# Attention over 512-query groups: logits computed with keys on partitions, the softmax shift and the row sums carried by row 0 of the contraction

**Profiler page.** The page is one execution under the profiler, slowest core; times in us unless marked ns, Lnnn a source line. Parts: engine busy times, 40 slices in busy tenths (PEclk is TensorE's granted clock), DMA queues, the critical chain, the costliest instruction groups (busy, mean ns, idle before and its releaser), DMA issues.

```text
span 266.2 us, 5780 instructions
## 1 busy us (share of the span) xinstructions
PE 227.9 (86%) x1374; PEld 177.3 (67%) x1375; DVE 156.7 (59%) x591; ACT 145.0 (54%) x383; POOL 106.6 (40%) x183
## 2 busy tenths in 40 slices
PE   6989999999999999999999999944099698897920
PEld 5868666777776777776776675443098697796920
DVE  2376544759768859768568567155502556676820
ACT  2336575586686586686666665423004566776800
POOL 3840020320830730730701703520750647777770
PEclk9999999999999999999999999985559979999975
DMA  4999970011200211200211200100226535555300
GB/s 120 301 334 382 308 160 4 1 39 43 80 0 1 80 39 39 80 0 4 80 39 39 83 0 21 61 0 0 83 80 164 141 90 152 171 133 148 105 4 0
DMA packets 18810, 24.03 MB, mean 90 GB/s; under 512 B 4593, under 2 KB 14068, under 8 KB 18788
## 3 DMA queue, kind: packets, MB, share of 16 engines
q1 hardware_dynamic: 14724, 12.22, 16.9%
q0 software_dynamic: 4064, 11.56, 12.4%
HBM read 10.12 MB, written 12.01 MB: 83 GB/s over the span
## 4 chain that ended last, share of the span: by engine, by line
PE 75%; issue 7%; DVE 4%; ACT 3%; DMA 3%; POOL 3%; SPq 1%; POOLq 1%; ACTq 0%; DVEq 0%
PE ps_u L997 20%; PE ps_s L972 17%; PE ps_t L984 10%; PE ps_s L1126 7%; PE ps_t L1135 7%; PE ps_m L1009 2%; PE ps_m L935 2%; PE ps_m L1027 2%; POOL expert_rows L454 2%; PE ps_s L943 1%; DMA wv_sb<-in_L_attn_Wv 1%; PE ps_m L1021 1%; PE ps_m L1118 1%; ACT pay L768 1%; PE ps_m L928 1%
## 5 line engine op out<-in xcount | busy, mean ns | idle before, releaser
L997 PE MATMUL ps_u<-probsT,values 128*128 128x512 f32 x128 | 65.7, 599 | 0.7 <-ACT probsT L815 0.7
L972 PE MATMUL ps_s<-keysT,qT 128*128 128x512 f32 (+1 forms) x192 | 54.3, 419 | 1.6 <-DVE keysT L530 1.1
L454 POOL DMA_INDIRECT expert_rows<-pay,position x32 | 32.2, 1007 | 50.8 <-DVE scan L676 36.6
L815 ACT COPY probsT<-ps_t 128x512 f32<-128x512 f32 x56 | 31.9, 585 | 33.5 <-PE ps_t L984 33.4
L484 POOL DMA_INDIRECT out<-probs x39 | 38.3, 982 | 24.4 <-ACT probs L899 13.5
L806 ACT ACTIVATE probs<-ps_s,neg_max 128x1024 f32<-128x1024 f32 x32 | 35.8, 1118 | 20.8 <-DVE neg_max L555 10.5
L555 DVE TENSOR_REDUCE neg_max<-ps_s 128x1 f32<-128x1024 f32 x32 | 39.1, 1224 | 12.4 <-PE ps_s L972 11.5
L972 PEld LDWEIGHTS ps_s<-keysT,qT 128*128 128x128 f32 x192 | 34.9, 188 | 13.9 <-issue 5.3
L984 PEld LDWEIGHTS ps_t<-ident,probs 128*128 128x128 f32 x256 | 30.8, 140 | 14.8 <-issue 8.1
L984 PE MATMUL ps_t<-ident,probs 128*128 128x128 f32 x256 | 37.2, 273 | 0.0
L907 ACT ACTIVATE probs<-ps_s,probs 128x128 f32<-128x128 f32 x78 | 24.4, 364 | 8.3 <-PE ps_s L1126 5.9
(11 more groups left out here) (112 smaller groups left out, 294.3 us busy)
## 6 DMA issues: line engine op xcount, KB each, us to landing
probs<-expert_rows SPq DMA_DIRECT2D x39, 130.0 KB, 2.3
expert_rows<-pad_rows POOLq DMA_DIRECT2D x1, 2600.0 KB, 21.1
expert_rows<-pad_rows POOLq DMA_DIRECT2D x1, 2470.0 KB, 12.0
values<-xn SPq DMA_DIRECT2D x8, 256.0 KB, 2.3
w_sb<-in_L_ffn_w SPq DMA_DIRECT2D x1, 1024.0 KB, 18.9
w_sb<-in_L_ffn_w SPq DMA_DIRECT2D x2, 512.0 KB, 17.6
out<-probs POOLq DMA_INDIRECT x39, 2.3
x_all<-in_L_attn_x SPq DMA_DIRECT2D x2, 256.0 KB, 3.2
```

Source lines behind the costliest of these rows:

```text
L454: pool.indirect_dma_start(out=table[:, :], out_offset=bass.IndirectOffsetOnAxis(ap=position[:, s, j:j + 1], axis=0), in_=pay[:, s, j, :], ...
L815: act.copy(probsT[:, c % 2, :], ps_t[c % 2][:, :]).then_inc(pT_copied[c % 2], 1)
L972: last = pe.matmul(ps_s[j % 2][:, h * G:(h + 1) * G], qT[:, s, qh, j * P:(j + 1) * P], keysT[:, kh, bass.ds(b * N + h * G, G)], start=(n = ...
L997: pe.matmul(ps_u[:, :], values[:, c, :], probsT[:, c % 2, :], start=(c == 0), stop=(c == KC - 1)).then_inc(mixed, 1)
```

**Starting point.**

| what | value |
|---|---|
| time, median of 3 | 264.45 us (264.39 to 267.1) |
| span of the profiled execution | 266.2 us |
| PE busy | 227.9 us (86%) |
| VectorE, ScalarE, GpSimd busy | 156.7, 145.0, 106.6 us |
| first logits / last attention output on PE | 15.74 us / 173.98 us |
| PE busy from 178 to 199 us | 9.63 of 21 us, granted clock 0.51 |
| GpSimd, scatters into the table | 32, mean 1007 ns |

**Task.**

```python
q = jnp.einsum('bne,de->bnd', xn, Wq)      # xn = layernorm(x)
k = jnp.einsum('bne,de->bnd', xn, Wk)
v = jnp.einsum('bne,de->bnd', xn, Wv)
logits = jnp.einsum('bnd,bmd->bnm', q, k)
x = x + jnp.einsum('bnm,bmv->bnv', jax.nn.softmax(logits, axis=-1) * NORM_FACT, v)
...
scores = jax.nn.softmax(xn2 @ w_router + b_router, axis=2)      # xn2 = layernorm(x)
# one expert per token: relu(xn2 @ w1[e] + b1[e]) @ w2[e] + b2[e], times its probability
x = x + out * expert_probs[..., None]
```

**Modification.** The logits are computed transposed, keys on partitions and 512 queries across, so the exponentials come out in the layout that the mixing product takes; the 32 transposes and 8 copies for each group are gone. The shift has to be a value for each column now. A high-part-only product (`near`, one pass in place of three, queries on partitions) gives the maxima on VectorE; four small bf16 products (`shift_rows`) put them, negated, along a row, and ScalarE copies that into row 0 of the queries' high part. Since softmax does not change when a constant is added to a row, one input feature is taken out of the weights (column 0 is subtracted from all) and the normalized rows carry a one in column 0 instead: row 0 of the contraction then adds the shift, and row 0 of the mixed values is the sum of the exponentials. The value weights get a 129th column that passes this sum, and its reciprocal scales the residual. The normalized rows are all kept in SBUF, so the DMA copies of `values` are gone. All loops of the attention are unrolled, group g-1 is finished while group g is computed (9 iterations), and the order of the work on every engine is new. Scatters of a group are issued one iteration later, around the next group's normalization. The expert blocks are as before, in buffers and PSUM of their own.

```diff
-        values = sb("values", [P, KC, D])
-        probs = sb("probs", [P, 2 * T * N])
-        qT = sb("qT", [P, 2, 2, G], F32R)
-        probsT = sb("probsT", [P, 2, G])
-        xn = sb("xn", [P, 2, T, D])
+        qT = sb("qT", [P, 3, 2, G], F32R)
+        probsT = sb("probsT", [P, KC, G])
...
+        ps_max = ctx.enter_context(nc.psum_tensor("ps_max", [P, N], F32))
+        ps_st = [ctx.enter_context(nc.psum_tensor(f"ps_st{n}", [P, G], F32)) for n in range(2)]
+        ps_mix = ctx.enter_context(nc.psum_tensor("ps_mix", [P, G], F32))
+        ps_t = ctx.enter_context(nc.psum_tensor("ps_t", [P, G], F32))
+        ps_x = ctx.enter_context(nc.psum_tensor("ps_x", [P, G], F32))
+        ps_r = ctx.enter_context(nc.psum_tensor("ps_r", [P, G], F32))
+        ATT = N // T
...
-            def load_values(b):
-                for h in range(2):
-                    sp.wait_ge(xn_ready, T * (2 * b + h + 1))
-                    apart(sp)
-                    wait(sp, mixed, KC * (2 * b - 1) + T * h + T)
-                    apart(sp)
-                    sp.dma_start(values[:, T * h:T * h + T, :], xn[:, h, :, :]).then_inc(values_in[h], 16)
-
-            load_values(0)
...
+            pool.memset(wvT[:, D:D + 1], 0.0).then_inc(unit_column, 1)
+            pool.wait_ge(unit_column, 1)
+            pool.memset(wvT[0:1, D:D + 1], 1.0).then_inc(unit_column, 1)
...
+            for g in range(GROUPS + 1):
+                if g + T < GROUPS:
+                    scale_rows(g + T)
+                if g >= 2:
+                    number_rows(g - 2)
+                    scatter_rows(g - 2, (0, 1))
+                if g >= 1:
+                    scale_x1(g - 1)
+                if g >= 2:
+                    scatter_rows(g - 2, (2, 3))
+            number_rows(LAST)
+            scatter_rows(LAST, (0, 1, 2, 3))
...
+            def row_max(g, j):
+                dve.wait_ge(near_psum, T * g + j + 1)
+                wait(dve, shift_psum, g - 1)
+                dve.tensor_reduce(out=neg_max[:, g % 2, j:j + 1], in_=ps_max[:, :], axis=AX.X,
+                                  op=ALU.max, negate=True).then_inc(max_ready, 1)
+
+            def residual(r):
+                dve.wait_ge(att_psum, r + 1)
+                att = ps_max[:, :].rearrange("p (j c) -> p j c", c=ATT)
+                dve.reciprocal(weight[:, r % 2, :], att[:, :, D]).then_inc(weight_ready, 1)
+                dve.wait_ge(weight_ready, r + 1)
+                wait(dve, rows_out[r % 2], scattered(r))
+                for j in range(T):
+                    dve.scalar_tensor_tensor(
+                        pay[:, r % 2, j, D:2 * D], att[:, j, 0:D], weight[:, r % 2, j:j + 1],
+                        x_all[:, r * T + j, :], ALU.mult, ALU.add).then_inc(x1_ready, 1)
...
+            dve.tensor_scalar(wq_c[:, :], wq_sb[:, :], wq_sb[:, 0:1], None, ALU.subtract).then_inc(centred, 1)
+            dve.tensor_scalar(wk_c[:, :], wk_sb[:, :], wk_sb[:, 0:1], None, ALU.subtract).then_inc(centred, 1)
...
+            stats1_of(1)
+            norm_rows(0)
+            dve.wait_ge(v_in, 16)
+            dve.tensor_scalar(wv_c[:, :], wv_sb[:, :], wv_sb[:, 0:1], NORM, ALU.subtract, ALU.mult)\
+               .then_inc(centred, 1)
+            dve.wait_ge(m_hi, 1)
+            tt(m_hl[:, 1, :], ps_x[:, 0:D], m_hl[:, 0, :].bitcast(F32), ALU.subtract).then_inc(m_lo, 1)
+            xT_lo_of(0)
+            stats1_of(2)
+            q_lo_of(0)
+            row_max(0, 0)
+            xT_lo_of(1)
+            row_max(0, 1)
+            stats1_of(3)
+            row_max(0, 2)
+            q_lo_of(1)
+            row_max(0, 3)
+            xT_lo_of(2)
+            dve.wait_ge(router_in, 32)
+            dve.wait_ge(consts, CONSTS)
+
+            for g in range(GROUPS + 1):
+                if g >= 2:
+                    probability(g - 2)
+                    place_rows(g - 2)
+                if g + T < GROUPS:
+                    stats1_of(g + T)
+                if g + 3 < GROUPS:
+                    xT_lo_of(g + 3)
+                if g >= 1:
+                    residual(g - 1)
+                    stats2_of(g - 1)
+                if g + 2 < GROUPS:
+                    q_lo_of(g + 2)
+                if g + 1 < GROUPS:
                     for j in range(T):
...
+                        row_max(g + 1, j)
+                if g >= 1:
+                    choose(g - 1)
+            probability(LAST)
+            place_rows(LAST)
...
+            def shift_of(g):
+                act.wait_ge(shift_psum, g + 1)
+                act.copy(qT[0:1, g % 3, 0, :], ps_x[0:1, :]).then_inc(shift_row, 1)
+
+            def exponentials(g, c):
+                n = KC * g + c
+                act.wait_ge(st_psum, n + 1)
+                wait(act, mixed, n + 1 - KC)
+                act.activation(probsT[:, c, :], ps_st[c % 2][:, :], ACT.Exp).then_inc(exp_ready, 1)
...
+            def near(g, j):
+
+                b = g // PER_BATCH
+                pe.wait_ge(q_hi, g + 1)
+                pe.wait_ge(xT_hi, PER_BATCH * (b + 1))
+                wait(pe, max_ready, T * g + j)
+                wait(pe, x1_ready, T * (g - 1))
+                for h in range(N // G):
+                    last = pe.matmul(ps_max[:, h * G:(h + 1) * G], qT[:, g % 3, 0, j * P:(j + 1) * P],
+                                     keysT[:, 0, b * N + h * G:b * N + (h + 1) * G], start=True, stop=True)
+                last.then_inc(near_psum, 1)
+
+            def shift_rows(g):
+
+                pe.wait_ge(max_ready, T * g + T)
+                pe.wait_ge(q_lo, min(g + 2, GROUPS))
+                for j in range(T):
+                    last = pe.matmul(ps_x[:, j * P:(j + 1) * P], neg_max[:, g % 2, j:j + 1].to_broadcast([P, P]),
+                                     ident_b[:, :], start=True, stop=True)
+                last.then_inc(shift_psum, 1)
+
+            def logits(g, c):
+                n = KC * g + c
+                if c == 0:
+                    pe.wait_ge(q_lo, g + 1)
+                    pe.wait_ge(shift_row, g + 1)
+                    pe.wait_ge(xT_lo, PER_BATCH * (g // PER_BATCH + 1))
+                wait(pe, exp_ready, n - 1)
+                at = (g // PER_BATCH) * N + c * P
+                for i, (kh, qh) in enumerate(HI_LO):
+                    last = pe.matmul(ps_st[c % 2][:, :], keysT[:, kh, at:at + P], qT[:, g % 3, qh, :],
+                                     start=(i == 0), stop=(i == 2))
+                last.then_inc(st_psum, 1)
+
+            def mix(g, c):
+                if c == 0:
+                    wait(pe, mixedT_ready, g)
+                pe.wait_ge(exp_ready, KC * g + c + 1)
+                pe.matmul(ps_mix[:, :], xn[:, (g // PER_BATCH) * KC + c, :], probsT[:, c, :],
+                          start=(c == 0), stop=(c == KC - 1)).then_inc(mixed, 1)
+
+            def attend(r):
+                pe.wait_ge(mixedT_ready, r + 1)
+                pe.wait_ge(wvT_ready, 1)
+                pe.wait_ge(unit_column, 2)
+                pe.wait_ge(max_ready, T * min(r + 2, GROUPS))
+                for j in range(T):
+                    last = pe.matmul(ps_max[:, j * ATT:j * ATT + D + 1],
+                                     mixedT[:, r % 2, j * P:(j + 1) * P], wvT[:, :], start=True, stop=True)
+                last.then_inc(att_psum, 1)
...
+            near(0, 0)
+            near(0, 1)
+            queries(1)
+            near(0, 2)
+            transpose_rows(2)
+            near(0, 3)
+            pe.wait_ge(ident_ready, 3)
+            shift_rows(0)
+
+            for g in range(GROUPS + 1):
+                now, back = g < GROUPS, g >= 1
+                if now:
+                    logits(g, 0)
+                if back:
+                    mix(g - 1, 7)
+                if now:
+                    logits(g, 1)
+                if g + 3 < GROUPS:
+                    transpose_rows(g + 3)
+                if now:
+                    mix(g, 0)
+                if back:
+                    attend(g - 1)
+                if now:
+                    logits(g, 2)
+                    mix(g, 1)
+                if g + 2 < GROUPS:
+                    queries(g + 2)
+                if now:
+                    logits(g, 3)
+                if g + 1 < GROUPS:
+                    near(g + 1, 0)
+                if now:
+                    mix(g, 2)
+                    logits(g, 4)
+                if g + 1 < GROUPS:
+                    near(g + 1, 1)
+                if now:
+                    mix(g, 3)
+                    logits(g, 5)
+                if g + 1 < GROUPS:
+                    near(g + 1, 2)
+                if back:
+                    transpose_xn2(g - 1)
+                if now:
+                    mix(g, 4)
+                if g + 1 < GROUPS:
+                    near(g + 1, 3)
+                if now:
+                    logits(g, 6)
+                if back:
+                    router(g - 1)
+                if now:
+                    mix(g, 5)
```

(246 more changed lines are left out.)

604 lines of the change are left out of this document (114 added, 490 removed).

**Effect.** Slower: a run takes 4.5% more time than it did.

The changed kernel takes 277.84 us (277.06 to 278.26) against 265.28 us: ratio 1.0448, interval 1.0388 to 1.0508. It is slower by 4.5%, outside the predicted range.

A forecast was written before the change was run, and what follows sets the result against it. TensorE was taken to limit the attention. From 264.45 us, 3 gained by the last attention output, 2 lost on VectorE behind it and 3.5 gained in the scatter queue gave about 260 us, range 252 to 268.

The forecast's parts named there:

- TensorE is the limit, a step falls from 19.8 to 18.6 us of work: Attention step on TensorE: transposes removed (3.5 us), maxima's products (1.9 us) and shift rows (0.4 us) added, leaving 18.6 us.
- VectorE takes 0.7 us of each step, so eight steps gain 4 us: Attention: TensorE waits 0.7 us a step for VectorE's maxima; a step takes 19.3 us, 0.5 us gained in each of eight.
- The sum: Whole kernel: 264.45 - 3 (last attention output earlier) + 2 (last residual later) - 3.5 (scatter queue), about 260 us.
- The last steps and the missing drain give 8 us, the start costs 9: Attention's ends: lighter last steps and no draining step gain about 8 us; logits beginning near 26 us lose 9 us.
- The net forecast: End of attention: the last attention output, at 173.98 us before, moves some 3 us earlier.
- The tail: Behind the last attention output: placing group 6 first loses up to 2 us; its scatters leaving the queue gain 3 to 4.
- The thin start drops the clock: Attention start, strongest way to slower: TensorE's granted clock drops from 2.4 to 1.2 GHz; with VectorE's chain, near 270 us.
- The other half of that reason: Attention steps, slower case: VectorE's chain keeps each at 20.5 us; slower by over 1% had chance 0.22.

**Why the prediction was wrong.**

**Main cause of the outcome.** The change is 4.5% slower mainly because GpSimd, which executes its instructions in program order, was given them in a bad order. In two of the steps, four operations on a later group's normalization and two scatters stood ahead of the four operations that give the scale of the normalization before the routing, of the group just attended; TensorE stood idle for 2.2 us and then ran at 1.2 GHz for some 3.3 us, so these steps took 22.7 us in place of 19.2. With that one block of four operations moved, both steps took 19.3 us, and the six steps after the first attention output took 114.4 us in place of 121.1. The ratio fell from 1.0448 to 1.011, 9 us of the 12.6; the intervals of the two ratios allow 6 to 12, and the trace shows 6.7 us in the steps. The Trainium skill, "PSUM — Partial Sum Buffer", section "Engine vs sequencer instructions", says that the queues of ScalarE, VectorE and GpSimd are strict FIFO; the trace agrees, with a scale whose statistics were ready at 70.9 us and that starts at 73.83 us behind a scatter that had started at 72.75.

**The remainder.** GpSimd's wait for the padding stores (to 38.9 us) stood ahead of the fifth group's normalization, which ScalarE works ahead of exponentials that TensorE needs. With the order mended, the gaps of the start filled with dummy transposes and that wait moved, the ratio is 0.9998; with everything but the moved wait it is 1.0261 (1.0161 to 1.0361). The wait also hid every gain at the start: with a full clock from 24 us, or first logits 3.2 us earlier, the first attention output came at 50.0 to 50.9 us, 2.4 to 3.3 us later than in the changed kernel. In these traces the wait ended 0.8 to 1.6 us later; and TensorE, further ahead, stood idle for 3.4 to 6.4 us up to about 44 us, where it had stood 1.1 us in the changed kernel, and then ran at a granted clock of 0.50, which goes with the other 1.6 to 1.7 us. Between the trace of the changed kernel and the one with everything mended, the last attention output moved from 184.06 to 173.25 us, by 10.8 us: 6.7 in the steps, 4.1 ahead of the first output.

**"TensorE is the limit, a step falls from 19.8 to 18.6 us of work."** Near: 18.8 to 19.0 us busy in the ordinary steps of 19.1 to 19.2. Over the attention TensorE's work fell by an estimated 8.4 us at full clock.

**"VectorE takes 0.7 us of each step, so eight steps gain 4 us."** This is the step that failed. It looked for the new limit on VectorE, in maxima behind placing, residual and statistics. In ordinary steps TensorE waits 0.2 us for anything, and the VectorE work was the same (13.7 us) with and without the stall. The sum had no term for GpSimd inside the attention, although the change gave it scatters on either side of a scale; two scatters cost 2.4 us and a scale 2.0 us, readable from the trace of before. So the first six steps lost 4.1 us; with GpSimd's order alone mended they gained 2.6, against 3 forecast for six of the eight.

**"The last steps and the missing drain give 8 us, the start costs 9."** Together 1 us lost; measured 6.1 us lost. This is a second step that failed. The first output came only 1.4 us later, but the time between the last two outputs grew from 10.7 to 15.4 us in every version: the drain had transposed and mixed one group, what replaces it also makes its logits. The two terms cannot be told apart by the outputs, since the changed kernel has made fewer logits when its first output comes. The net forecast was a last output 3 us earlier, and it came 10.2 us later: of the 13.2 us between them 8.1 are in the steps and 5.1 here. With order and wait mended and the start filled, it came 0.6 us earlier, so even there the forecast was 2.4 us too good.

**The tail.** Forecast were 1.5 us net gained between the last output and the read of the expert table, measured 0.9. The scatters of the second last group, said to stand in the way of the last group's, ended at 190.95 us in the kernel before, just after the last group's positions were there (190.5 us), so little stood to be gained from moving them.

**"The thin start drops the clock."** Right as a fact, and it was in the reason given for a slower outcome: 1.2 GHz (granted clock 0.50) from about 23 to 29.9 us, after a stretch from 14 to 23 us in which TensorE was busy for 4.5 us. Its price was hidden at first: filling the gaps gained nothing until the wait for the padding was moved, and then 1.4 us. The other half of that reason, VectorE holding each step at 20.5 us, did not happen.

**Not settled.** With GpSimd's order alone mended, executions took from 268.1 to 273.9 us, and only the last was traced. Whether in the others the padding stores landed earlier, or the gap behind them was too short to cost the clock, is not shown. The moved wait is resolved by the times only where the dummy transposes stand (1.0261 to 0.9998); without them the ratios are 1.011 and 1.0055, with intervals that overlap. The wait was not moved in the changed kernel by itself.

**What to carry to other kernels.**

When the order of work on every engine is rewritten, write down for each in-order queue, also for the idle-looking ones, what stands ahead of the one operation that the limiting engine waits for next; here GpSimd was busy for 8 of 22.7 us and still set the step. A wait for a long store belongs ahead of its first user, not ahead of a loop. Where an edit gains nothing though the trace shows its local effect, look for a fixed time that all variants meet, here the landing of the stores at 39 to 40.5 us; an engine that reaches it earlier only waits longer.

**What the runs showed of the hardware.**

A single gap was enough to halve TensorE's clock in the midst of a dense stretch: it stood idle from 75.8 to 78.0 us, and the granted clock was 0.50 from 78 to 81 us, so that two matmuls of the mixing product took 1.91 us, against 1.02 us at full clock. The wait of 2.2 us thus cost 3.5 us. A gap of 1.14 us in the same execution (to 43.09 us) left the granted clock at 1.00, while gaps of 3.4 to 6.4 us at the same place, in the four runs with an edit and the padding wait in its old place, were followed by 0.50 up to 47 us. Of the 2.4 to 3.3 us by which the first output came later there, 1.6 to 1.7 are left when the later end of the padding wait is taken off.
